# A patch table of vertical pixel pairs in place of whole 2x2 patches

**Profile.** How to read it: one execution, slowest core, us unless ns; L and a number is a source line. 1 busy time by engine, 2 the same in 40 slices (tenths; PEclk the granted TensorE clock), 3 DMA queues, 4 the chain that set the end, 5 groups by cost and what they waited for, 6 DMA issues and landing times.

```text
span 3543.6 us, 53827 instructions
## 1 busy us (share of the span) xinstructions
PE 2887.7 (81%) x14049; PEld 2146.1 (61%) x14049; DVE 2606.8 (74%) x8120; ACT 1625.0 (46%) x3209; POOL 1818.5 (51%) x1908
## 2 busy tenths in 40 slices
PE   2888869999999999999999998565545999999733
PEld 2555547666666666666666666333324888888632
DVE  2555499999999999999999998676772444444466
ACT  0333335555555555555555555666651222222211
POOL 0000067767676667777667674276675444444300
PEclk9999989999999999999999999666667999999855
DMA  5888779999999999999999997455534777776698
GB/s 176 243 243 245 217 308 409 409 409 409 409 409 409 407 408 407 406 405 404 403 405 405 404 405 282 147 180 180 167 133 155 216 215 216 214 214 213 197 308 278
DMA packets 423817, 1069.36 MB, mean 302 GB/s; under 512 B 45896, under 2 KB 169928, under 8 KB 423500
## 3 DMA queue, kind: packets, MB, share of 16 engines
q0 software_dynamic: 215808, 759.59, 54.3%
q1 hardware_dynamic: 207820, 307.63, 29.0%
HBM read 872.23 MB, written 194.81 MB: 301 GB/s over the span
## 4 chain that ended last, share of the span: by engine, by line
DMA 46%; PE 19%; DVE 13%; issue 8%; ACT 5%; POOL 5%; SPq 4%; DVEq 0%; ACTq 0%; POOLq 0%
DMA patch<-patch_table,index 38%; PE banks L1336 8%; PE banks L1326 6%; DVE banks L817 4%; DMA xin<-in_x 3%; POOL patch_table L503 3%; DMA ygot<-results 3%; SPq L396 2%; DVE blend L817 2%; POOL patch L492 2%; DMA patch_table<-tok,to_row 2%; DVE fin L1119 1%; PE banks L1317 1%; ACT banks L591 1%; PE banks L1148 1%
## 5 line engine op out<-in xcount | busy, mean ns | idle before, releaser
L492 POOL DMA_INDIRECT patch<-patch_table,index x1296 | 1215.9, 938 | 963.3 <-DVE bnmv L831 459.4
L1222 PE MATMUL banks<-samp,wdcn 128*128 128x256 f32 x5184 | 1227.6, 380 | 0.0
L817 DVE SCALAR_TENSOR_TENSOR banks<-patch,weight,banks 128x256 f32<-128x256 f32 x2592 | 1119.5, 483 | 103.3 <-ACT banks L591 61.8
L1222 PEld LDWEIGHTS banks<-samp,wdcn 128*128 128x128 f32 x5184 | 935.9, 191 | 100.5
L591 ACT ACTIVATE banks<-patch,weight 128x256 f32<-128x256 f32 x1296 | 615.9, 478 | 706.1 <-DMA patch<-patch_table,index 466.8
L1209 PE MATMUL banks<-ident,blend 128*128 128x128 f32 x2592 | 478.8, 294 | 160.8 <-DVE blend L817 127.7
L817 DVE SCALAR_TENSOR_TENSOR blend<-patch,weight,banks 128x256 f32<-128x256 f32 x1296 | 560.8, 474 | 0.0
L1209 PEld LDWEIGHTS banks<-ident,blend 128*128 128x128 f32 x2592 | 262.0, 141 | 471.9 <-issue 359.4
L520 POOL DMA_INDIRECT results<-yrow,dest_i x320 | 307.0, 959 | 346.5 <-DVE yrow L1060 269.6
L503 POOL DMA_INDIRECT patch_table<-tok,to_row x288 | 295.4, 1026 | 217.2 <-DVE to_row L998 134.3
L598 ACT ACTIVATE samp<-banks 128x512 f32<-128x512 f32 x648 | 375.3, 579 | 47.3 <-PE banks L1222 46.8
(11 more groups left out here) (158 smaller groups left out, 2420.5 us busy)
## 6 DMA issues: line engine op xcount, KB each, us to landing
patch_table<-xn SPq DMA_DIRECT2D x192, 384.0 KB, 4.9
wexp<-in_experts SPq DMA_DIRECT2D x80, 641.0 KB, 4.2
xrow<-patch_table SPq DMA_DIRECT2D x160, 258.0 KB, 2.8
ygot<-results SPq DMA_DIRECT2D x72, 512.0 KB, 5.0
patch<-patch_table,index POOLq DMA_INDIRECT x1296, 20.2
xin<-in_x SPq DMA_DIRECT2D x48, 384.0 KB, 5.4
conv_result<-cres SPq DMA_DIRECT2D x36, 512.0 KB
co<-conv_result SPq DMA_DIRECT2D x36, 512.0 KB
```

The lines of the kernel that those rows point to most:

```text
L492: pool.indirect_dma_start(patch[:, n % SLOTS, :], None, table, bass.IndirectOffsetOnAxis(ap=index[:, tile, k:k + 1], axis=0),).then_inc(ga ...
L817: ins = nc.vector.scalar_tensor_tensor(blend[:, t % 2, j] if c == CORNERS - 1 else acc, patch[:, n % SLOTS, c * C:(c + 1) * C], weight[:, ...
L1222: last = nc.tensor.matmul(cv_ps[g % 2][:, m], wdcn[:, h, k, m * P:(m + 1) * P], samp[:, t % 2, h], start=(k == 0 and h == 0 and m == 0), s ...
```

**Timings so far.**

| what | value |
|---|---|
| median of 3 runs | 3543.22 us (3540.07 to 3546.07) |
| the profiled execution | 3545.43 us, span 3543.6 us |
| busy share: TensorE, VectorE, ScalarE, GpSimd | 81%, 74%, 46%, 51% |
| stores to the table (192) | first at 45.3 us, last at 428.9 us |
| gathers (1,296) | first at 459.8 us, last at 2178.7 us, median 0.937 us of GpSimd each |
| HBM read, written | 872.23 MB, 194.81 MB |

**Task.**

```python
def _bilinear_gather(x, py, px):
    y0 = jnp.floor(py)
    x0 = jnp.floor(px)
    wy1 = py - y0
    wx1 = px - x0
    wy0 = 1.0 - wy1
    wx0 = 1.0 - wx1
    def gather(yi, xi):
        valid = (yi >= 0) & (yi <= H - 1) & (xi >= 0) & (xi <= W - 1)
        yc = jnp.clip(yi, 0, H - 1).astype(jnp.int32)
        xc = jnp.clip(xi, 0, W - 1).astype(jnp.int32)
        idx = (yc * W + xc).reshape(B, 1, K * H * W)
        g = jnp.take_along_axis(x_flat, idx, axis=2).reshape(B, C, K, H, W)
        return g * valid.astype(x.dtype)[:, None]
    return (gather(y0, x0) * (wy0 * wx0)[:, None] + gather(y0, x0 + 1.0) * (wy0 * wx1)[:, None]
            + gather(y0 + 1.0, x0) * (wy1 * wx0)[:, None] + gather(y0 + 1.0, x0 + 1.0) * (wy1 * wx1)[:, None])

x = x + batchnorm_relu(einsum(sampled * mask, w_dcn) + b_dcn)   # sampled from layernorm(x)
t = tokens of x;  t = t + moe(layernorm(t))                     # 8 experts, top 2
```

**Modification.** An entry becomes 2 KB: a vertical pair of pixels, one above the other, with 97 pair rows of 98 columns per image. The two neighbouring entries of a row, 4 KB that lie together, are the four pixels of a patch; a gather still fills 1,024 numbers per partition, from an entry's start. A group is stored by three stores: its three inner pairs of rows from an overlapping view of `xn` (2 KB pieces), and its first and last rows as halves of pairs (1 KB pieces). The table tensor is cut to what the token rows need; its entries behind the image (1,628 of 20,640) are zeroed by 13 stores. The weights are put in the order of the new corners.

```diff
@@ -40,9 +40,13 @@
 TILES = N // P
 IMG_TILES = HW // P
 WP = W + 2
-ENT = W + 1
+ENT_Y = H + 1
+ENT_X = W + 2
+ENTRY = 2 * C
+ENTRIES = B * ENT_Y * ENT_X
 PATCH = CORNERS * C
 ZLAG = 3
+STORES = 3
 
 
 SP_PIX = 256
@@ -81,14 +85,15 @@
                      grid_y, grid_x, ident_in, fold_in, iota_in, before_in, sums_in, first_in, block_row_in,
                      block_owner_in, block_end_in, token_in, row_in, out):
 
-    table = nc.dram_tensor("patch_table", [B * ENT * ENT, PATCH], F32).ap()
+    table = nc.dram_tensor("patch_table", [BLOCKS * BLOCK * ROW // ENTRY, ENTRY], F32).ap()
     conv = nc.dram_tensor("conv_result", [P, HALVES, N], F32).ap()
 
 
+    spare = table[ENTRIES:]
     rows = table.rearrange("n k -> (n k)")[0:BLOCKS * BLOCK * ROW].rearrange("(n w) -> n w", w=ROW)
 
     results = nc.dram_tensor("results", [BLOCKS * BLOCK + TOP * N, C], F32).ap()
-    patches = table.rearrange("(r e) (k c) -> r e k c", e=ENT, k=CORNERS)
+    pairs = table[0:ENTRIES].rearrange("(r e) c -> r e c", e=ENT_X)
 
     with ExitStack() as ctx:
         def sb(name, shape, dt=F32, scope=ctx):
@@ -134,7 +139,7 @@
 
         s1 = ExitStack()
         xpad = sb("xpad", [P, HALVES, (H + 2) * WP], F32, s1)
-        zeros = sb("zeros", [ENT, 2 * C], F32, s1)
+        zeros = sb("zeros", [P, ENTRY], F32, s1)
         woff = sb("woff", [P, HALVES, 3, 3, JP], F32, s1)
         boff = sb("boff", [JP, 1], F32, s1)
         xin = sb("xin", [P, 2, HALVES, GP], F32, s1)
@@ -380,21 +385,26 @@
                 sp.dma_start(boff[0:OFFS, :], b_off).then_inc(consts_in, 16)
 
                 for b in range(B):
-                    r0 = b * ENT
-                    sp.dma_start(patches[r0, :, 0:2, :], zeros[:, :].rearrange("p (k c) -> p k c", c=C)).then_inc(frame_out, 16)
-                    sp.dma_start(patches[r0 + H, :, 2:4, :], zeros[:, :].rearrange("p (k c) -> p k c", c=C)).then_inc(frame_out, 16)
-                    for col, dx in ((0, 0), (W, 1)):
-                        sp.dma_start(patches[r0 + 1:r0 + ENT, col, dx, :], zeros[0:H, 0:C]).then_inc(frame_out, 16)
-                        sp.dma_start(patches[r0:r0 + H, col, 2 + dx, :], zeros[0:H, 0:C]).then_inc(frame_out, 16)
+                    r0 = b * ENT_Y
+                    sp.dma_start(pairs[r0, 1:1 + W, 0:C], zeros[0:W, 0:C]).then_inc(frame_out, 16)
+                    sp.dma_start(pairs[r0 + H, 1:1 + W, C:], zeros[0:W, 0:C]).then_inc(frame_out, 16)
+                    for col in (0, W + 1):
+                        sp.dma_start(pairs[r0:r0 + ENT_Y, col, :], zeros[0:ENT_Y, :]).then_inc(frame_out, 16)
+
+                for n in range(0, spare.shape[0], P):
+                    left = min(P, spare.shape[0] - n)
+                    sp.dma_start(spare[n:n + left], zeros[0:left, :]).then_inc(frame_out, 16)
 
                 def store_patches(i, s):
 
                     sp.wait_ge(normalised, i + 1)
-                    row = i // IMG_GROUPS * ENT + i % IMG_GROUPS * ROWS + 1
-                    for dy in range(2):
-                        for dx in range(2):
-                            sp.dma_start(patches[bass.ds(row - dy, ROWS), 1 - dx:ENT - dx, 2 * dy + dx, :]
-                                         .rearrange("r e c -> e r c"), xn[:, s]).then_inc(table_out[s], 16)
+                    row = i // IMG_GROUPS * ENT_Y + i % IMG_GROUPS * ROWS
+                    own = xn[:, s]
+                    both = bass.AP(own.tensor, own.offset, [list(own.ap[0]), [C, ROWS - 1], [1, ENTRY]])
+                    sp.dma_start(pairs[bass.ds(row + 1, ROWS - 1), 1:1 + W, :].rearrange("r e c -> e r c"), both).then_inc(table_out[s], 16)
+                    sp.dma_start(pairs[bass.ds(row, 1), 1:1 + W, C:].rearrange("r e c -> e (r c)"), xn[:, s, 0]).then_inc(table_out[s], 16)
+                    sp.dma_start(pairs[bass.ds(row + ROWS, 1), 1:1 + W, 0:C].rearrange("r e c -> e (r c)"),
+                                 xn[:, s, ROWS - 1]).then_inc(table_out[s], 16)
 
                 with sp.Fori(0, GROUPS // 2 - 1) as q:
                     for s in range(2):
@@ -415,9 +425,9 @@
                     sp.dma_start(xx[:, s], x[:, :, bass.ds(g * MG, MG)]).then_inc(g_loaded[s], 16)
 
 
-                sp.wait_ge(frame_out, 16 * B * 6)
+                sp.wait_ge(frame_out, 16 * (B * 4 + -(-spare.shape[0] // P)))
                 for s in range(2):
-                    sp.wait_ge(table_out[s], 16 * CORNERS * (GROUPS // 2))
+                    sp.wait_ge(table_out[s], 16 * STORES * (GROUPS // 2))
                     sp.wait_ge(conv_out[s], 16 * (SGROUPS // 4))
                 sp.wait_ge(bnst_done, SGROUPS)
                 for s in range(2):
@@ -479,9 +489,9 @@
             @block.gpsimd
             def _(pool):
 
-                pool.wait_ge(frame_out, 16 * B * 6)
+                pool.wait_ge(frame_out, 16 * (B * 4 + -(-spare.shape[0] // P)))
                 for s in range(2):
-                    pool.wait_ge(table_out[s], 16 * CORNERS * (GROUPS // 2))
+                    pool.wait_ge(table_out[s], 16 * STORES * (GROUPS // 2))
                 pool.wait_ge(places_done, 1)
                 for n in range(SAMPLES):
                     tile, k = n // (ST * TAPS) * ST + n % ST, n % (ST * TAPS) // ST
@@ -490,7 +500,7 @@
                     if n >= SLOTS:
                         pool.wait_ge(slot_free, n - SLOTS + 1)
                     pool.indirect_dma_start(
-                        patch[:, n % SLOTS, :], None, table,
+                        patch[:, n % SLOTS, :], None, table[0:ENTRIES],
                         bass.IndirectOffsetOnAxis(ap=index[:, tile, k:k + 1], axis=0),
                     ).then_inc(gathered[n % SLOTS], 16)
 
@@ -746,7 +756,7 @@
                     nc.vector.reciprocal(lnr[:], lnstd[:]).then_inc(dve1, 1)
                     dve.wait_ge(dve1, step + 3)
 
-                    dve.wait_ge(table_out[s], i // 2 * CORNERS * 16)
+                    dve.wait_ge(table_out[s], i // 2 * STORES * 16)
                     if inside_loop(i) or i >= 2:
                         dve.wait_ge(back_done, i - 1)
                     for r in range(ROWS):
@@ -793,12 +803,12 @@
                         link(nc.vector.tensor_scalar(f, f, float(W - 1), None, ALU.min))
                         link(nc.vector.tensor_tensor(hi[:, a], p, f, ALU.subtract))
                         link(nc.vector.tensor_scalar(lo[:, a], hi[:, a], -1.0, 1.0, ALU.mult, ALU.add))
-                    link(nc.vector.scalar_tensor_tensor(tmp[:], flo[:, 0], float(ENT), flo[:, 1], ALU.mult, ALU.add))
-                    link(nc.vector.tensor_scalar(index[:, tiles], tmp[:], float(b * ENT * ENT + ENT + 1), None, ALU.add))
+                    link(nc.vector.scalar_tensor_tensor(tmp[:], flo[:, 0], float(ENT_X), flo[:, 1], ALU.mult, ALU.add))
+                    link(nc.vector.tensor_scalar(index[:, tiles], tmp[:], float(b * ENT_Y * ENT_X + ENT_X + 1), None, ALU.add))
                     link(nc.vector.tensor_tensor(lo[:, 0], lo[:, 0], mask[:, tiles], ALU.mult))
                     link(nc.vector.tensor_tensor(hi[:, 0], hi[:, 0], mask[:, tiles], ALU.mult))
                     for c in range(CORNERS):
-                        wy, wx = (hi if c // 2 else lo)[:, 0], (hi if c % 2 else lo)[:, 1]
+                        wy, wx = (hi if c % 2 else lo)[:, 0], (hi if c // 2 else lo)[:, 1]
                         link(nc.vector.tensor_tensor(weight[:, tiles, :, c], wy, wx, ALU.mult))
```

**Predicted.** It took store and load transfers to bound the image stage, DMA the gathers. Some 46 groups at 1.15 us give back 53 us, less about 12 for clearing: net 41, so 3,502 us, between 3,478 and 3,530 (8 in 10).

**Outcome.** The edit saved 1.6% of the run time.

The changed kernel takes 3487.54 us (3484.14 to 3491.11) against 3543.05 us, a ratio of 0.9842 with a 95% interval of 0.983 to 0.9855: 55.5 us faster. The profiled spans are 3485.2 and 3543.6 us.

The account below looks back on a forecast made before the run.

Parts of the forecast that it names:

- the reason given for the old pace: Image stage: stores stand between normalised rows and next load; DMA busy 0.86 at 246 GB/s, 1.97 MB a group, TensorE waits.
- Transfers then no longer set the pace.: Image stage: a group moves 1.18 MB instead of 1.97, 4.8 us at the same rate, so TensorE should set the pace.
- about 7.0: Image stage: TensorE's four pieces, 0.86, 1.04, 4.18 and 0.75 us, make 6.83 us a group, about 7.0 with small gaps.
- reading the old pace as 8.15: Image stage: a pair of groups takes 16.3 us between loads of the same buffer, so one group takes 8.15 us.
- about 12 us: Ahead of the first table store: 13 new clearing stores, 3.3 MB, less 0.4 MB of frame, cost this at 246 GB/s.
- to cost the same: Gather stage, bound by DMA: reads stay 4 KB descriptors, now at 2 KB steps, one gather per 1.30 us as before.
- The feared split into two reads of 2 KB: Gather stage: two 2 KB reads cost 188 ns against 162, adding 16%, ending near 3,775 us; slower overall had chance 0.10.
- priced a 2 KB transfer at 94 ns: Gather stage: 2 KB cost estimated from 63 ns for a store packet of about 1.1 KB and 162 ns for 4 KB.

**Why the prediction was right, and where its sum was off.**

The prediction was 3,502 us, 41 us less than before, in a range of 3,478 to 3,530; measured were 3487.54 us, 55.5 less. The direction and the stage were right, two terms of the sum were mis-sized, and the reason given for the old pace was only half of it. Both made the gain too small, so the time fell into the range by its width and not because one miss made up for the other.

- **The main cause.** The gain comes from the loads of the image stage. Each stood in one queue behind the table stores of an earlier group, so that draining the stores lay on the loop load, normalise, store, next load. With half of the store bytes gone the pace fell from 8.08 to 6.60 us a group, 66.6 us over 45 steps. Issuing the stores twice, which puts the bytes back in the same place, gave 8.04 us a group and 3556.07 us: the gain was gone. Leaving all bytes as before the change and only issuing the load ahead of the stores gave 6.67 us a group and 3477.88 us, a ratio of 0.9799 where the change has 0.9842. So it was not that the engines could not move the bytes in the time; it was that the load waited for them. From the first store of a group to the landing of the load behind it passed 9.5 us before the change and 6.5 after; with every store issued twice it was 9.3, and with the change's bytes in two stores of 1 KB pieces 6.2, at an unchanged 6.60 us a group. TensorE's granted clock rose as well, from 0.91 to 1.00 between 100 and 340 us, but the chain of the kernel before has TensorE only in the transposes of a loaded group, 1.68 us in one turn and 1.09 in the next. If all of that difference is the clock's, it is worth 0.3 us a group at most, an estimate from these two turns.
- **"Transfers then no longer set the pace."** The prediction named the place of the stores in the loop, but then took the gain to come from the volume alone: 1.97 MB a group at the 246 GB/s and the DMA share of 0.86 that it read from the stage. That rate is the bytes over the time, whatever took the time, so it cannot tell what set the pace. At that share a loop with a wait in it and a full engine look alike. Reordering alone brought the share to 0.97 and 243 GB/s to 293, which shows that the wait was the limit.
- **The new pace, "about 7.0" as the sum of four matmul pieces of TensorE, 46 times.** Measured: 6.60 us, 45 times, 66.6 us in place of 53. The pieces' durations overlap (the convolution's 4.18 us start 4.02 us ahead of the sums that follow it), and after the change the chain runs otherwise: convolution 4.18, sums 0.60, ScalarE's shift of about 1.6 with its issue, and 0.19. The two sets of transposes run while ScalarE works. This is the larger miss: 0.40 us over 45 steps is 18 us, of which reading the old pace as 8.15 in place of 8.08, and 46 steps in place of 45, took back some 4. The kernel before already showed the new pace in one turn without a wait for a load, from these sums to the next ones at 217.33 us, 6.56 us later:

```profile
210.77 0.75 PE L1177 MATMUL banks<-fold,zsh 96*128 96x27 f32 x6
```

- **The cost of clearing the spare entries less the smaller frame, "about 12 us".** The transposes of the third group came 8.4 us later than before the change. With the clearing moved behind the stores they came 11.2 us earlier than with it ahead, and the kernel took 3479.53 us, a ratio of 0.9809 to the kernel before where the change has 0.9842. So the clearing cost about 11 us, where its 3.3 MB at 246 GB/s come to 13.6. The other 2.8 us came back from the smaller frame or from the smaller stores of the first group, which also stand ahead of the third group's load; no run parts the two.
- **The gathers, "to cost the same".** Right: 1,718.9 us before and 1,720.4 after between the first and the last, at 409 GB/s and a share of 1.03 in both. The feared split into two reads of 2 KB did not come: the software queue has 215,808 packets in both profiles. From the last gather on the kernels take 1,364.9 and 1,362.9 us.

The sum as measured, to the first gather: 66.6 less 8.4 less 0.3 elsewhere is 57.9 us; 1.5 is lost in the gathers and 2.0 come back behind them, 58.4 in the spans, 55.5 in the medians.

The Trainium skill, page "DMA: Bandwidth & Descriptors", section "Queues, rings and completion order", says that each DMA engine consumes the descriptors of a queue in ring order. The traces agree as far as they go: from the first store to the landed load it was 9.5 us behind 1.57 MB of stores and 6.5 behind 0.79 MB. The time from the load's own issue does not show it by itself: it was 5.4 us before the change and 3.8 after, but 4.0 behind 1.57 MB in six stores, and 5.2 behind 0.79 MB in two.

**What to carry to other kernels.**

Where loads and stores share a queue, look at what stands ahead of the load in program order, before cutting bytes: a load that needs only a free buffer should not be issued behind stores that need a computed result. A DMA share of 0.85 with waits for loads is no proof of a full engine; move the load and see whether the share rises. When a wait is taken away, find the next loop across engines (here TensorE and ScalarE, 6.57 us), since a sum of one engine's overlapping durations misses it. Whether the change with the load ahead gains more was not tried.

**What the runs showed that was not expected.**

- Between pieces of 1 and 2 KB, writes to the table cost nearly by the byte, not by the piece. At one pace, 736 packets a group, with stores in pieces of 1 and 2 KB, held a DMA share of 0.62, and 1,024 packets with the same bytes all in stores of 1 KB pieces held 0.64. The Trainium skill, page "Perfetto Trace Analysis", section "DMA Optimizations", says that DMAs under 2 KB have a significant overhead per transfer. Each store here carries 96 to 576 KB and only its pieces are that small, so no run here shows that rule; if it is taken to mean pieces, the 0.02 of share is all that they cost.
- In engine time a group of 1.97 MB took 0.85 x 8.08 x 16 = 110 us before the change, 56 ns per 1,000 bytes. The gathers, one per 1.30 us and each of 128 reads of 4 KB, take 162 ns of an engine for a read, 40 ns per 1,000 bytes. The prediction priced a 2 KB transfer at 94 ns, between a store packet and a gather's read; at 56 ns per 1,000 bytes a store of that size takes 115 ns. What a gather's read of 2 KB costs was not measured.
- TensorE's granted clock was 0.50, the lower of its levels, from 30 to 60 us in the changed kernel, where TensorE stood idle for 37.5 us up to the third group's transposes. It was 1.00 there before the change (idle for 29.5 us) and with the clearing moved behind the last store (26.7 us), but also 1.00 with every store issued twice, where the idle time was the longest, 40.0 us; so the length of the idle time alone does not tell the level. From the third group's transposes to the seventh's took 27.97 us in the changed kernel and 27.46 with the clearing moved. That is no price for the clock, as the latter ran at 0.50 too from 65 to 70 us.
